# Keys and queries fetched in four parts, one per head group, in an attention kernel on one core

## The diff under test

A fetch now covers one head group of four heads, so there are four fetches instead of three, each of six key copies, a mask copy and six query copies. Group 0 is fetched at unit 24, group 1 at unit 26, group 2 at unit 40, group 3 at the start of the next block. The first chunk of each group waits for its own part; so group 1's first chunk has a wait that it did not have. The amount of bytes is the same; 13 more copies are issued per block.

```diff
-FETCHES = ((slice(0, 8), 2), (slice(8, 12), 3), (slice(12, 16), 4))
+FETCH_AT = (24, 26, 40)
...
             def fetch_keys(n, blk, k, blk_b, first):
 
-                hs, groups = FETCHES[k]
+                hs = slice(HG * k, HG * k + HG)
                 for buf in range(2):
-                    hold(sp, parts_out[buf], 16 * blk.uses_through(3 if k == 0 else 8, buf))
+                    hold(sp, parts_out[buf], 16 * blk.uses_through(3 if k < 2 else 8, buf))
                 if not first:
-                    hold(sp, scores_ready, 104 * (n - 1) + 26 * groups)
+                    hold(sp, scores_ready, 104 * (n - 1) + 26 * (k + 1))
...
             def fetch_queries(blk, k):
 
-                hs, _ = FETCHES[k]
+                hs = slice(HG * k, HG * k + HG)
                 for buf in range(2):
-                    hold(sp, parts_out[buf], 16 * blk.uses_through(4 if k == 0 else 8, buf))
+                    hold(sp, parts_out[buf], 16 * blk.uses_through(4 if k < 2 else 8, buf))
...
-                    if blk.prep is not None and (u == 26 if blk.attends else piece == ("K", 0, 3)):
-                        fetch_keys(n + 1, blk, 0, blk.prep_b, blk.n0 < 0)
-                    if blk.prep is not None and (u == 26 if blk.attends else piece == ("Q",)):
+                    if blk.prep is not None and blk.attends and u in FETCH_AT:
+                        fetch_keys(n + 1, blk, FETCH_AT.index(u), blk.prep_b, False)
+                        fetch_queries(blk, FETCH_AT.index(u))
+                    if blk.n0 < 0 and piece == ("K", 0, 3):
+                        fetch_keys(n + 1, blk, 0, blk.prep_b, True)
+                    if blk.n0 < 0 and piece == ("Q",):
                         fetch_queries(blk, 0)
-                    if blk.prep is not None and (u == 40 if blk.attends else piece == ("K", 1, 3)):
-                        fetch_keys(n + 1, blk, 1, blk.prep_b, blk.n0 < 0)
+                        fetch_keys(n + 1, blk, 1, blk.prep_b, True)
                         fetch_queries(blk, 1)
+                    if blk.n0 < 0 and piece == ("K", 1, 3):
+                        fetch_keys(n + 1, blk, 2, blk.prep_b, True)
+                        fetch_queries(blk, 2)
...
-                if c == 0 and gg != 1:
-                    pe.wait_ge(k_in[max(gg - 1, 0)], 112 * (at + 1))
-                    pe.wait_ge(q_in[max(gg - 1, 0)], 96 * (at + 1))
+                if c == 0:
+                    pe.wait_ge(k_in[gg], 112 * (at + 1))
+                    pe.wait_ge(q_in[gg], 96 * (at + 1))
```

More of the change, by code:

```diff
@@ L342, in build @@
         parts_out = [sem(f"parts_out{k}") for k in range(2)]
-        k_in = [sem(f"k_in{k}") for k in range(3)]
-        q_in = [sem(f"q_in{k}") for k in range(3)]
+        k_in = [sem(f"k_in{k}") for k in range(NG)]
+        q_in = [sem(f"q_in{k}") for k in range(NG)]
         ctx_in = sem("ctx_in")
@@ L464, in split_out @@
                     if not first:
-                        for k in range(3):
+                        for k in range(NG):
                             hold(sp, q_in[k], 96 * (blk.n + 1))
@@ L472, in split_out @@
                     if not first:
-                        for k in ((0,), (1, 2))[m]:
+                        for k in (2 * m, 2 * m + 1):
                             hold(sp, k_in[k], 112 * (blk.n + 1))
@@ L479, in fetch_keys @@
             def fetch_keys(n, blk, k, blk_b, first):
-                hs, groups = FETCHES[k]
+                hs = slice(HG * k, HG * k + HG)
                 for buf in range(2):
-                    hold(sp, parts_out[buf], 16 * blk.uses_through(3 if k == 0 else 8, buf))
+                    hold(sp, parts_out[buf], 16 * blk.uses_through(3 if k < 2 else 8, buf))
                 if not first:
-                    hold(sp, scores_ready, 104 * (n - 1) + 26 * groups)
-                nh, m = hs.stop - hs.start, hs.start // 8
+                    hold(sp, scores_ready, 104 * (n - 1) + 26 * (k + 1))
+                m = k // 2
                 rows = slice(DH * hs.start - P * m, DH * hs.stop - P * m)
@@ L490, in fetch_keys @@
                                  ).then_inc(k_in[k], 16)
-                sp.dma_start(kst[RP:RP + 1, hs, :], scr_mask[blk_b].unsqueeze(0).unsqueeze(0).broadcast_to([1, nh, S])
+                sp.dma_start(kst[RP:RP + 1, hs, :], scr_mask[blk_b].unsqueeze(0).unsqueeze(0).broadcast_to([1, HG, S])
                              ).then_inc(k_in[k], 16)
             def fetch_queries(blk, k):
-                hs, _ = FETCHES[k]
+                hs = slice(HG * k, HG * k + HG)
                 for buf in range(2):
-                    hold(sp, parts_out[buf], 16 * blk.uses_through(4 if k == 0 else 8, buf))
-                m = hs.start // 8
+                    hold(sp, parts_out[buf], 16 * blk.uses_through(4 if k < 2 else 8, buf))
+                m = k // 2
                 rows = slice(DH * hs.start - P * m, DH * hs.stop - P * m)
@@ L523, in visit @@
                     maker = Block(blk.n0 - 1, blk.i, None, 0, None, 0)
-                    fetch_keys(n, maker, 2, attended_batch(blk), blk.n0 == 0)
-                    fetch_queries(maker, 2)
+                    fetch_keys(n, maker, 3, attended_batch(blk), blk.n0 == 0)
+                    fetch_queries(maker, 3)
                 if blk.n0 == 0:
```

## The computation

```
layer 0:  a = layernorm(ctx); Q = x Wq^T; K = a Wk^T; V = a Wv^T
          x = x + tanh(gate) * (softmax(Q K^T / 4) V) Wo^T
layer 1:  h = layernorm(x);  q = h q_w + q_b;  k = ctx k_w + k_b;  v = ctx v_w + v_b
          x = x + softmax(q k^T / 4) v cproj_w + cproj_b
          x = x + gelu(layernorm(x) fc_w + fc_b) proj_w + proj_b
```

## Where the time went without the edit

| | |
|---|---|
| median of the runs | 2141.55 us |
| the profiled execution | 2143.75 us |
| its span | 2142.0 us |
| mean granted TensorE clock | 0.953 of full |
| busy: PE, DVE, ACT, POOL | 94%, 66%, 59%, 20% of the span |

### One profiled run, no edit

The page is one execution under the profiler, slowest core; times in us unless marked ns, Lnnn a source line. Parts: engine busy times, 40 slices in busy tenths (PEclk is TensorE's granted clock), DMA queues, the critical chain, the costliest instruction groups (busy, mean ns, idle before and its releaser), DMA issues.

```text
span 2142.0 us, 45507 instructions
## 1 busy us (share of the span) xinstructions
PE 2015.5 (94%) x14940; PEld 1067.4 (50%) x14940; DVE 1419.6 (66%) x2389; ACT 1262.7 (59%) x2327; POOL 422.9 (20%) x441
## 2 busy tenths in 40 slices
PE   6799999999999999999999999999999999999997
PEld 4344545454544545445455455545554454554544
DVE  3576777767666775767657676676766667676752
ACT  2165656567555674656646575566655557565673
POOL 2040113103231032311222022310213103111020
PEclk9799999999999999999999999999999999999998
DMA  5425151432414242151421515134151432315100
GB/s 149 121 73 143 49 145 35 108 87 82 91 42 114 75 126 54 51 143 36 132 62 47 126 50 137 47 86 109 43 130 42 100 87 89 84 51 113 29 2 10
DMA packets 139706, 176.80 MB, mean 83 GB/s; under 512 B 32020, under 2 KB 110013, under 8 KB 137397
## 3 DMA queue, kind: packets, MB, share of 16 engines
q1 hardware_dynamic: 137301, 170.65, 31.5%
q10 hardware_dynamic: 2144, 2.90, 0.5%
HBM read 125.33 MB, written 48.16 MB: 81 GB/s over the span
## 4 chain that ended last, share of the span: by engine, by line
PE 46%; issue 23%; POOL 11%; DMA 8%; SPq 7%; DVE 3%; ACT 2%; POOLq 0%; ACTq 0%; DVEq 0%
PE p_sc L1112 11%; PE p_acc L1145 11%; PE p_mx L1132 9%; PE p_misc L1180 7%; POOL ctxn L589 5%; DMA qst<-scr_q 4%; POOL parts L620 3%; SPq L489 3%; DMA scr_k<-parts 3%; SPq L502 2%; PE p_misc L1218 2%; PE p_misc L1206 2%; DVE maxes L867 1%; PE p_misc L1173 1%; PE p_misc L1166 1%
## 5 line engine op out<-in xcount | busy, mean ns | idle before, releaser
L867 DVE TENSOR_REDUCE maxes<-p_mx 128x1 f32<-128x802 f32 x1024 | 986.0, 984 | 404.5 <-PE p_mx L1132 401.8
L777 ACT ACTIVATE prob<-p_sc 128x512 f32<-128x512 f32 (+1 forms) x1664 | 926.3, 595 | 431.6 <-PE p_sc L1112 422.4
L1112 PE MATMUL p_sc<-qst,kst 100*128 100x256 bf16 (+1 forms) x3328 | 666.8, 283 | 23.6 <-ACT prob L777 11.6
L1132 PE MATMUL p_mx<-kst,qst 97*128 97x401 bf16 x2048 | 545.7, 349 | 52.6 <-DMA qst<-scr_q 44.3
L1145 PE MATMUL p_acc<-prob,vals 128*17 128x256 f32 x6656 | 538.5, 397 | 3.5 <-ACT o_raw L785 3.2
L1112 PEld LDWEIGHTS p_sc<-qst,kst 100*128 100x128 bf16 (+1 forms) x3328 | 267.8, 101 | 530.0 <-ACT prob L777 224.7
L620 POOL TENSOR_TENSOR parts<-rest,parts 128x512 bf16<-128x512 f32 (+1 forms) x144 | 139.5, 969 | 696.2 <-DVE parts L958 696.1
L1132 PEld LDWEIGHTS p_mx<-kst,qst 97*128 97x128 bf16 x2048 | 195.1, 100 | 105.4 <-DMA qst<-scr_q 28.3
L1145 PEld LDWEIGHTS p_acc<-prob,vals 128*17 128x17 f32 x6656 | 111.3, 96 | 253.3 <-issue 195.1
L1180 PE MATMUL p_misc<-wv,ctxt 128*128 128x256 f32 x800 | 197.4, 389 | 2.0 <-DVE rest L947 2.0
L1173 PE MATMUL p_misc<-ctxt,wk 128*128 128x512 f32 x488 | 191.5, 515 | 1.0 <-ACT vals L731 0.7
(11 more groups left out here) (143 smaller groups left out, 1083.5 us busy)
## 6 DMA issues: line engine op xcount, KB each, us to landing
kst<-scr_k SPq DMA_DIRECT2D x96, 400.2 KB
kst<-scr_k SPq DMA_DIRECT2D x192, 200.1 KB
scr_k<-parts SPq DMA_DIRECT2D x96, 384.0 KB, 3.2
ctxn<-in_ctx_dram SPq DMA_DIRECT2D x16, 1536.0 KB
scr_q<-parts SPq DMA_DIRECT2D x16, 384.0 KB, 2.9
qst<-scr_q SPq DMA_DIRECT2D x96, 64.0 KB, 9.3
qst<-scr_q SPq DMA_DIRECT2D x192, 32.0 KB, 2.5
xin<-in_x_dram SPq DMA_DIRECT2D x8, 256.0 KB, 2.8
```

The costliest lines, as they stand in the source:

```text
L777: act.activation(prob[0:rows, u % 2, 2 * half:2 * half + 2, :].rearrange("p h t -> p (h t)"), p_sc[0:rows, half, :], ACT.Exp).then_inc(exp ...
L867: dve.tensor_reduce(maxes[:, c:c + 1], p_mx[:, c % 2, :, 0:CW], AX.XY, ALU.max).then_inc(chunk_done, 1)
L1112: ins = mm(p_sc[0:rows, half, T * q:T * q + T], kst[0:RB, h, P * j:P * j + rows], qst[0:RB, h, :], start=True, stop=True)
L1132: ins = mm(p_mx[:, c % 2, w, 0:CW], qst[0:RA, h, P * t:P * t + P], kst[0:RA, h, s0:s0 + CW], start=True, stop=True)
```

## A guess before measuring

PE, 94% busy, was taken to bound the kernel, losing time and clock waiting for queries in unit 34. 2143.75 - 39.7 (even) + 3.6 (odd) - 5.3 (setup) = 2102.4, on the median rounded to 2100; range 2085 to 2126.

## Timing with the edit

The edit saved 3.2% of the run time.

The changed kernel takes 2076.09 us (median of 4 runs, 2072.25 to 2077.01) against 2143.42 us of the kernel before in the same comparison: a ratio of 0.9676, 95% interval 0.9649 to 0.9704.

What follows compares the result with a forecast made beforehand.

Steps and rivals of the forecast that it cites:

- -41.8 + 7 x 0.3 = -39.7: Even blocks, units 34 to 38: the query wait's 41.8 us go, less 0.3 us a block for two tight places.
- the two tight places: Even blocks: K(1,1)'s write landing half a microsecond before K(1,3), and group 3's maxima copies needed earlier; 0.3 us a block together.
- -5.3: Setup block: fewer key bytes ahead of the Q write, so the first chunk can start about 66.8 instead of 72.13.
- So the 29.5 us stay: +0.6 x 6 = +3.6: Odd blocks 3 to 13: K(1,1)'s landing fixes the time, so the wait's 29.5 us remain and 0.6 us each is added.
- my bounds: Odd blocks: K(1,1)'s landing shifts by between -0.3 and +0.9 us against before.
- the +0.6: Odd blocks: K(1,1)'s write lands 0.6 us later per block, chosen nearer the saturated-queue bound.
- 6 x 6.4: Units 34 to 36 of odd blocks 3 to 13: 6.4 us needed per block without wait or half clock, against 67.86 in all.
- does not add: Odd blocks, unit 31: new 1.4 us stall for K(1,0) costs nothing, since K(1,1)'s later landing fixes the time behind it.
- Rival 2: Odd blocks gain too: K(1,1) lands into an emptier queue, clock stays up, half of 29.5, 15 us, so 2086; 11%.
- Rivals 1 and 3: Rival 1: even blocks keep part of the loss, 2128, 19%. Rival 3: slower, SP's two fetches decide, 2189, 5%.
- Rival 4: The change does not bite: K(1,0)'s write or the mask copy holds the queries back, 2142; 3%.
- theory 1: Experiments' theory: K(1,1)'s write landing holds ACT and fixes the time; the length of PE's idle stretch sets the clock.

Runs made afterwards that it cites:

- the six more copies: Changed kernel with six more 32 KB copies issued by SP behind group 1's fetch, HBM to an unused place in HBM; 2171.69 us, single run.
- The wait filled with work: Kernel before, with ten more matmuls of 401 columns on PE in unit 34 ahead of the first chunk's wait; 2115.76 us, ratio 0.9852.
- the split alone: Changed kernel's four fetches, but groups 0 and 1 both asked for at unit 26 in every attending block; 2163.02 us, ratio 1.0054 to the kernel before.
- the even blocks alone: Changed kernel with even blocks as they are (units 24 and 26), odd blocks asking for both groups at unit 26; 2123.68 us, ratio 0.9874.
- eight heads at unit 24: Kernel before, still three fetches, the eight-head one asked for at unit 24 instead of 26, setup block unchanged; 2157.01 us, ratio 1.0021.

## Looking back

### Why the prediction was wrong

**Even blocks: right.** The step "-41.8 + 7 x 0.3 = -39.7" measured -41.6. The queries land long before PE asks, and the two tight places cost nothing: every one of the seven windows is 9.62 or 9.63 us long. That they are tight is shown by the six more copies.

**Setup block: right.** "-5.3" was forecast; the first attending block's first scores start at 96.2 us instead of 102.2, 6.0 earlier.

**Odd blocks: the step that failed** is "So the 29.5 us stay: +0.6 x 6 = +3.6". From the windows, blocks 3 to 13 gained 24.0 - 7.9 = 16.1 us instead. The transfers came as forecast. The new stall in unit 31 was put at 1.4 us and measured 7.9 / 6 = 1.3. K(1,1)'s write was put at 19.25 us behind the start of fetch 0 and left SP 524.95 - 505.55 = 19.4 behind it. In block 3 ACT got its buffer 24.6 us after the Q write, at the lower end of my bounds; over the six blocks it was 24.7 on average, against 24.8 before, so the +0.6 was in truth -0.1. The landing did fix the time, and the idle time did stay: 7.9 us less in units 34 to 36, 7.9 more in unit 31. What was mis-sized is the term that I held fixed. I had worked out the 29.5 us as a length above 6 x 6.4, and that length holds two things: idle time, 13.4 us, which the landing fixes, and matmuls at half clock, 54.44 - 38.37 = 16.1 us, which it does not fix. A stall early in the block that "does not add" took idle time out of the later place, the clock stayed up, and the 16.1 us came free. The wait filled with work shows the same part by itself, without moving a copy.

One thing here is argued and not shown. The changed kernel has two differences in the odd blocks: the chunk's wait is gone, and a part of ACT's stall stands some 7 us earlier. No run has the first without the second and K(1,1)'s landing where it was. In the split alone and in the even blocks alone the chunk's wait is gone too, but K(1,1) lands later, PE stands 4.6 us and more in one stretch, and the clock falls.

**Blocks 1 and 14** were put at 0; they gained 1.5 and 1.6 us by their timelines, added up over units 30 to 36.

**The rivals.** Rival 2, with 11%, came closest: the clock did stay up in the odd blocks, and its half of 29.5, 15 us, is near the 16.1. That the size fits is in part luck, as its two reasons hold only halfway. K(1,1) did land faster behind its issue (3.0 us against 9.1), but no earlier; and the two idle stretches did not become one, they moved apart. The evidence against it, "ACT's wait is there whatever PE does", was true and beside the point. Rivals 1 and 3 (SP's price per copy) did not happen here, and the six more copies show that they were close: about 4 us of SP's time away. Rival 4 is refuted by the even blocks.

**The sum**: 41.6 (even) + 16.1 (odd) + 3.1 (blocks 1 and 14) + 6.0 (setup) = 66.8 of the 66.8 us by which the span fell; smaller differences elsewhere cancel. The profiled execution took 2077.01 us where the forecast's sum has 2102.4. Of these 25.4 us, 19.7 are the odd blocks 3 to 13 (+3.6 forecast, -16.1 measured), 3.1 blocks 1 and 14, 1.9 the even blocks and 0.7 the setup block.

What stays open: how long PE may stand before the clock falls. In the changed kernel unit 31 of the odd blocks 3 to 13 holds one idle stretch of 0.8 to 1.7 us and unit 34 one of 0.3 to 1.3, without a fall; in the kernel before the same blocks waited 0.9 to 1.7 us for queries and 0.3 to 1.4 us for ACT close behind, and it fell each time. The length of one stretch does not decide by itself, as theory 1 has it: in block 7 the longest was 0.87 us before, and the clock fell; now one of 1.66 us passes. No experiment varied the length of the stretches, or the work between them, by itself.

### What to carry to other kernels

A wait's cost is its idle time and the matmuls that run at half clock behind it. Split a stretch's excess by PE's busy time before deciding which part a later pin keeps: the pin keeps the idle time, and the clock's part can go free when the idle stretch is filled with work, as the ten matmuls show, or when a part of it comes earlier in the block, as in the changed kernel. In this kernel each copy of a fetch has a price on SP, some 0.6 us whether it is 32, 200 or 400 KB, and a fetch that is moved forward in SP's list must be followed to the last write that it passes.

### What the runs showed of the hardware

Useless work made a kernel faster: ten more matmuls in each of fifteen waits, some 1.7 to 1.9 us each, gave 0.9852 (0.9813 to 0.989), as PEclk stayed at 1.00 behind thirteen of them. Six more copies of 32 KB cost SP 3.70 us, 0.62 each, much the same as key copies of 200 KB (3.77 us for six).

And a clock that falls inside a long wait is paid for behind it. With eight heads at unit 24, PEclk was 0.65 in unit 31, where PE was idle for 9 of 10.5 us, and its busy time there was no longer than in the changed kernel (1.51 against 1.53 us). The price stands in unit 32: that block's window, then the same unit in the changed kernel.

```profile
543.05:549.09 6.04, 6.04 (x22) 3.47 (x23) 3.79 (x8) 2.47 (x5) 2.38 (x2) 0.50 0.19 65
```

```profile
521.50:524.67 3.17, 3.17 (x22) 2.07 (x23) 3.13 (x7) 1.51 (x3) 2.38 (x2) 1.00 0.60 134
```

At PEclk 0.50 the unit took 2.9 us longer. Over the six odd blocks unit 32 took 34.2 us there, 15 more than undisturbed.
